# Router logits as fp32 products, one w1 scaling on ScalarE, and a new order of side work in a gated cross-attention and mixture-of-experts kernel

**Profile.** How to read it: one execution, slowest core, us unless ns; L and a number is a source line. 1 busy time by engine, 2 the same in 40 slices (tenths; PEclk the granted TensorE clock), 3 DMA queues, 4 the chain that set the end, 5 groups by cost and what they waited for, 6 DMA issues and landing times.

```text
span 826.1 us, 22790 instructions
## 1 busy us (share of the span) xinstructions
PE 721.2 (87%) x7172; PEld 586.0 (71%) x7173; DVE 621.2 (75%) x1519; ACT 439.2 (53%) x873; POOL 374.8 (45%) x339
## 2 busy tenths in 40 slices
PE   3799989898988986656879899999999999999993
PEld 1367767666666665444668789877898989999983
DVE  3488898989898988885588877656777777777771
ACT  3388878788888874743634233333333333333330
POOL 4264656979697878405053233211213422233332
PEclk9699999999999998757999999999999999999997
DMA  7533526373727172655253232222265323233322
GB/s 181 140 82 119 143 83 168 110 192 100 204 84 205 48 206 97 186 171 171 81 169 66 41 52 47 50 35 41 35 185 115 54 48 51 42 47 51 51 27 27
DMA packets 67567, 82.71 MB, mean 100 GB/s; under 512 B 7072, under 2 KB 61600, under 8 KB 67296
## 3 DMA queue, kind: packets, MB, share of 16 engines
q1 hardware_dynamic: 53968, 63.44, 27.7%
q0 software_dynamic: 13520, 18.23, 13.0%
HBM read 44.25 MB, written 29.00 MB: 89 GB/s over the span
## 4 chain that ended last, share of the span: by engine, by line
PE 60%; DVE 17%; ACT 7%; DMA 6%; issue 6%; POOL 2%; DVEq 1%; SPq 0%; ACTq 0%; POOLq 0%
PE psum L945 52%; PE psum L1029 4%; DVE arena L1388 3%; DVE neg_max L1515 2%; PE psum L969 2%; DMA stage<-in_w2T 2%; DMA rows_r<-expert_rows 2%; ACT arena L816 2%; PE psum L1094 1%; DVE arena L1415 1%; DVE late L1561 1%; DMA acc_rows<-v_y,y_idx 1%; ACT rows_w L786 1%; DVE v_z L1544 1%; ACT rows_b L786 1%
## 5 line engine op out<-in xcount | busy, mean ns | idle before, releaser
L945 PE MATMUL psum<-v_z,w_hi 128*128 128x256 f16 (+1 forms) x1280 | 205.3, 266 | 10.4 <-ACT late L882 6.2
L945 PE MATMUL psum<-arena,late 128*128 x1728 | 196.1, 274 | 7.2 <-DVE v_y L1587 2.7
L882 ACT ACTIVATE late<-psum,b_s 128x256 f32<-128x256 f32 (+1 forms) x320 | 124.5, 452 | 146.5 <-PE psum L945 146.0
L945 PEld LDWEIGHTS psum<-arena,late 128*128 128x128 f16 x1728 | 169.4, 98 | 28.3 <-issue 8.1
L945 PE MATMUL psum<-v_z,w_lo 128*128 128x256 f16 (+1 forms) x640 | 169.5, 265 | 0.0
L945 PEld LDWEIGHTS psum<-v_z,w_hi 128*128 x1280 | 115.7, 99 | 32.2 <-issue 12.5
L729 POOL DMA_INDIRECT out<-v_y,y_idx x40 | 63.9, 1597 | 147.4 <-DVE v_y L1587 105.8
L729 POOL DMA_INDIRECT acc_rows<-v_y,y_idx x32 | 51.8, 1618 | 158.4 <-DVE v_y L1587 141.5
L816 ACT ACTIVATE arena<-psum,neg_max 128x512 f32<-128x512 f32 x128 | 88.7, 693 | 30.9 <-DVE neg_max L1515 30.3
L1561 DVE TENSOR_TENSOR late<-late 128x512 f16<-128x512 f32 x144 | 99.3, 693 | 4.7
L1388 DVE TENSOR_TENSOR arena<-psum,arena 128x512 f16<-128x512 f32 x128 | 87.3, 682 | 11.0 <-ACT arena L830 10.8
(11 more groups left out here) (229 smaller groups left out, 1154.2 us busy)
## 6 DMA issues: line engine op xcount, KB each, us to landing
arena<-arena SPq DMA_DIRECT2D x96, 128.0 KB, 2.4
rows_r<-expert_rows SPq DMA_DIRECT2D x32, 260.0 KB
stage<-in_w1T SPq DMA_DIRECT2D x16, 512.0 KB
stage<-in_w2T SPq DMA_DIRECT2D x16, 512.0 KB
arena<-in_x SPq DMA_DIRECT2D x8, 512.0 KB, 4.3
late<-in_x SPq DMA_DIRECT2D x8, 512.0 KB, 5.1
acc_rows<-late SPq DMA_DIRECT2D x8, 512.0 KB, 2.9
arena<-in_ctxT SPq DMA_DIRECT2D x8, 384.0 KB, 5.5
```

What stands on the lines that cost most here:

```text
L882: last = act.activation(hid[:, m, cols], bank_h[m][:, cols], ACT.Gelu, bias=b1_s[:, bass.ds(e * HC + 2 * m + i, 1)], scale=1.0 / W_SCALE)
L945: last = pe.matmul(dst, a, b_, start=start and i == 0, stop=stop and i == len(pairs) - 1)
```

**Starting point.**

| quantity | value |
|---|---|
| median of 3 runs | 830.94 us (828.13 to 831.98) |
| profiled execution: time / span | 827.84 us / 826.1 us |
| TensorE matmul (PE) busy | 721.2 us, 87% |
| VectorE (DVE) busy | 621.2 us, 75% |
| ScalarE (ACT) busy | 439.2 us, 53% |
| GpSimd (POOL) busy | 374.8 us, 45% |
| mean granted TensorE clock | 0.948 |

**Task.**

```python
x = x + tanh(g_xattn[0]) * (attention(layernorm(x), ctx) @ Wo.T + bo)
xf = layernorm(x)
logits = _ln(xf, router_ln_scale, router_ln_bias) @ router_w.T + router_b     # (T, 8)
topw, topi = top_k(softmax(logits), 2);  topw /= topw.sum()
h = gelu(_ln(xf, ls_e, lb_e) @ W1_e.T + B1_e);  y_e = h @ W2_e.T + B2_e       # W1_e 1024 x 256
x = x + tanh(g_ffn[0]) * sum_e gate_e * y_e
```

**Patch.** The turned z is stored once, as fp32, in place of a high and a low part (ScalarE wrote a high part and a copy, GpSimd the low part). The logits are made of 8 fp32 products in place of 24 float16 ones. One of the two w1 scalings of a batch goes from GpSimd to ScalarE. The logits step moves from unit 12 to 11, prefix from 15.5 to 15, the routing steps and the exponential of the gap move with them, and ScalarE's w1 high parts move from units 4 and 5 to 5 and 6. GpSimd's low parts of z fall away, so that in its list the scale of x and the scatter stand directly behind the w1 low parts. The rest of the diff is the numbering of the steps, since turned x and turned z now signal separately.

```diff
-        UNIT_OF = {..., "zT0": 9.5, "zT1": 10, "v0": 10.5, "v1": 11.5, "logits": 12, "prefix": 15.5}
+        UNIT_OF = {..., "zT0": 9.5, "zT1": 10, "v0": 10.5, "logits": 11, "v1": 11.5, "prefix": 15}
-        AT = {..., "gap": 14, "w1_high": (4, 5), ...}
+        AT = {..., "gap": 13, "w1_scale": 4, "w1_high": (5, 6), ...}
-        ROUTE = {(12, 3): (0, 1, 2, 3, 4, 5), (13, 0): (6,), (13, 1): (7,), (13, 3): (8, 9, 10, 11), (14, 2): (12,),
-                 (14, 3): (13,), (15, 0): (14,), (15, 1): (15, 16)}
+        ROUTE = {(11, 3): (0, 1, 2), (12, 0): (3, 4), (12, 1): (5, 6, 7), (13, 0): (8, 9), (13, 1): (10, 11), (14, 1): (12, 13, 14),
+                 (15, 0): (15, 16)}
# GpSimd, one batch
-                w1_scale(b * 2, 0)
-                w1_scale(b * 2 + 1, 1)
+                w1_scale(b * 2)
...
-                for step in steps_of(b):
-                    if step.kind == "zT":
-                        turned_low(step)
                 if b + X_AHEAD < B:
                     scale_of_x(b + X_AHEAD)
# ScalarE, side step
-                if step.turned:
-                    act.activation({"xT": xT_hi, "zT": zrT_hi}[step.kind][:, c, :], src, ACT.Copy).then_inc(turned_hi, 1)
+                if step.kind == "xT":
+                    act.activation(xT_hi[:, c, :], src, ACT.Copy).then_inc(turned_hi, 1)
                     wait(act, turned_lo, step.k - 1)
-                    act.activation(turned[step.half], src, ACT.Copy).then_inc(turned_copied, 1)
+                    act.activation(turned[c], src, ACT.Copy).then_inc(turned_copied, 1)
+                elif step.kind == "zT":
+                    act.activation(zrT[:, c, :], src, ACT.Copy).then_inc(zT_copied, 1)
# ScalarE, in a unit
+                    if u == AT["gap"] and not first:
+                        gap(b - 1)
...
+                        if s == 1 and u == (0 if final else AT["w1_scale"]):
+                            act.wait_ge(stage_in[1], b * 16 + 16)
+                            act.activation(stage[1][:, :], stage[1][:, :], ACT.Copy, scale=W_SCALE).then_inc(stage_scaled[1], 1)
# TensorE, logits
-                        pairs = []
-                        for k in range(DC):
-                            pairs += three(zrT_hi[:, k, toks], zrT_lo[:, k, toks], rw_hi[:, k, :], rw_lo[:, k, :])
-                        last = products(dst[:, j * E:(j + 1) * E], pairs)
+                        last = products(dst[:, j * E:(j + 1) * E], [(zrT[:, k, toks], rw_sc[:, k, :]) for k in range(DC)])
# VectorE, setup and the steps behind the last batch
-            v.tensor_copy(rw_hi[:, :, :], rw_sc[:, :, :]).then_inc(dve, 1)
...
-            finish("zT0", "zT1")
```

More of the change, by code:

```diff
@@ L132, in build @@
         oT_lo = late[:, 3584:4096].bitcast(F16).rearrange("p (c s) -> p c s", c=DC)
-        zrT_hi = late[:, 4096:4608].bitcast(F16).rearrange("p (c s) -> p c s", c=DC)
-        zrT_lo = late[:, 4608:5120].bitcast(F16).rearrange("p (c s) -> p c s", c=DC)
+        zrT = late[:, 4096:5120].rearrange("p (c s) -> p c s", c=DC)
         x2 = late[:, 5120:6144].rearrange("p (j d) -> p j d", j=NT_TOK)
@@ L169, in build @@
         rw_raw, rw_sc = sb("rw_raw", [P, DC, E]), sb("rw_sc", [P, DC, E])
-        rw_hi, rw_lo = sb("rw_hi", [P, DC, E], F16), sb("rw_lo", [P, DC, E], F16)
         rbias = sb("rbias", [P, E])
@@ L227, in build @@
         turned_hi, turned_copied, turned_lo = sem("turned_hi"), sem("turned_copied"), sem("turned_lo")
+        zT_copied = sem("zT_copied")
         score_mm, max_done, exp_done = sem("score_mm"), sem("max_done"), sem("exp_done")
@@ L239, in build @@
         rows_ready, rows_sent = sem("rows_ready"), sem("rows_sent")
-        stage_scaled, stage_hi, stage_lo = sem("stage_scaled"), sem("stage_hi"), sem("stage_lo")
+        stage_scaled, stage_hi, stage_lo = [sem(f"stage_scaled{i}") for i in range(2)], sem("stage_hi"), sem("stage_lo")
         w2_hi_done, w2_lo_done = sem("w2_hi_done"), sem("w2_lo_done")
@@ L256, in build @@
         UNIT_OF = {"oT0": 1, "oT1": 1.5, "xT0": 2, "out0": 2.5, "xT1": 3, "out1": 3.5, "k0": 5, "k1": 6, "q0": 7, "q1": 8,
-                   "zT0": 9.5, "zT1": 10, "v0": 10.5, "v1": 11.5, "logits": 12, "prefix": 15.5}
+                   "zT0": 9.5, "zT1": 10, "v0": 10.5, "logits": 11, "v1": 11.5, "prefix": 15}
         BOTH = list(UNIT_OF)
-        AT = {"ctx_high": 0, "z_norm": (7, 7, 8, 8), "gap": 14, "w1_high": (4, 5), "x_stats": (6, 7, 8, 9), "x_norm": (13, 13, 14, 14),
+        AT = {"ctx_high": 0, "z_norm": (7, 7, 8, 8), "gap": 13, "w1_scale": 4, "w1_high": (5, 6), "x_stats": (6, 7, 8, 9), "x_norm": (13, 13, 14, 14),
@@ L262, in build @@
               "z_stats": (3, 3, 4, 4), "o_norm": (5, 9, 14)}
         X_AHEAD = 2
-        ROUTE = {(12, 3): (0, 1, 2, 3, 4, 5), (13, 0): (6,), (13, 1): (7,), (13, 3): (8, 9, 10, 11), (14, 2): (12,),
-                 (14, 3): (13,), (15, 0): (14,), (15, 1): (15, 16)}
+        ROUTE = {(11, 3): (0, 1, 2), (12, 0): (3, 4), (12, 1): (5, 6, 7), (13, 0): (8, 9), (13, 1): (10, 11), (14, 1): (12, 13, 14),
+                 (15, 0): (15, 16)}
         NEEDS = {"q0": "xT1", "logits": "zT1", "out0": "oT1"}
-        TURNED = ("xT", "zT")
@@ L273, in build, with __init__ @@
-        TURNED_STEPS, OWN_STEPS = 4 * B - 2, 12 * B + 2
+        TURNED_STEPS, OWN_STEPS = 2 * B, 12 * B
+        FREED_BY = {"xT": turned_copied, "zT": zT_copied}
+        READY_BY = {"xT": turned_lo, "zT": zT_copied}
         class Step:
-            def __init__(self, name, turned, bank, n, k, hi, bank_before, needs):
+            def __init__(self, name, bank, n, k, hi, bank_before, needs):
                 self.taken = int(UNIT_OF[name])
                 self.name, self.unit, self.bank, self.n, self.k, self.hi = name, UNIT_OF[name], bank, n, k, hi
-                self.turned = turned
@@ L284, in __init__, with numbered @@
                 self.kind, self.half = name.rstrip("01"), int(name[-1]) if name[-1].isdigit() else 0
                 self.bank_before, self.needs = bank_before, needs
-        def numbered(names, n0, turned0, own0, hi0, kinds=TURNED):
-            steps, turned, own, hi, at = [], turned0, own0, hi0, {}
+        def numbered(names, n0, own0, hi0, xT0, zT0):
+            steps, hi, at = [], hi0, {}
+            count = {"xT": xT0, "zT": zT0, "own": own0}
             for i, name in enumerate(names):
-                is_turned = name.rstrip("01") in kinds
+                kind = name.rstrip("01")
+                of = kind if kind in FREED_BY else "own"
@@ L293, in numbered @@
                 before = steps[i - 2] if i > 1 else None
[L294 to L299, removed]
@@ L300, in numbered @@
-            return steps
-        FIRST = numbered(["k0", "k1", "xT0", "xT1", "q0", "q1", "v0", "v1"], 0, 0, 0, 0)
-        LAST = {step.name: step for step in numbered(POST, 16 * B - 8, TURNED_STEPS, OWN_STEPS - 8, 8 * B - 2, ())}
+                bank_before = (FREED_BY.get(before.kind, side_done), before.k + 1) if before else (side_done, own0 - 1 + i)
+                at[name] = (READY_BY.get(kind, side_done), count[of] + 1)
+                steps.append(Step(name, i % 2, n0 + i, count[of], hi, bank_before, at.get(NEEDS.get(name))))
@@ L307, in steps_of @@
+                count[of] += 1
+                hi += kind in ("oT", "k", "q", "v")
+            return steps
+        FIRST = numbered(["k0", "k1", "xT0", "xT1", "q0", "q1", "v0", "v1"], 0, 0, 0, 0, 0)
+        LAST = {step.name: step for step in numbered(POST, 16 * B - 8, OWN_STEPS - 6, 8 * B - 2, TURNED_STEPS, 2 * B - 2)}
         def steps_of(b):
-            if isinstance(b, int) and b == 0:
-                return numbered(PRE, 8, 2, 6, 6)
-            names = POST if isinstance(b, int) and b == B - 1 else BOTH
@@ L313, in steps_of @@
-            return numbered(names, b * 16, b * 4, b * 12, b * 8 + 4)
+            if b == 0:
+                return numbered(PRE, 8, 6, 6, 2, 0)
+            return numbered(POST if b == B - 1 else BOTH, b * 16, b * 12, b * 8 + 4, b * 2 + 2, b * 2 - 2)
         def wait(eng, s, n):
@@ L647, in w1_low, with w1_scale @@
                 pool.tensor_tensor(w1_lo[:, cols], stage[s][:, :], w1_hi[:, cols], ALU.subtract).then_inc(stage_lo, 1)
-            def w1_scale(n, s):
-                pool.wait_ge(stage_in[s], (n // 2 + 1) * 16)
-                pool.tensor_scalar(stage[s][:, :], stage[s][:, :], W_SCALE, None, ALU.mult).then_inc(stage_scaled, 1)
+            def w1_scale(n):
+                pool.wait_ge(stage_in[0], (n // 2 + 1) * 16)
+                pool.tensor_scalar(stage[0][:, :], stage[0][:, :], W_SCALE, None, ALU.mult).then_inc(stage_scaled[0], 1)
             def scatter(b):
@@ L664, in turned_low @@
             def turned_low(step):
-                dst_hi, dst_lo = {"xT": (xT_hi, xT_lo), "zT": (zrT_hi, zrT_lo)}[step.kind]
                 pool.wait_ge(turned_hi, step.k + 1)
                 pool.wait_ge(turned_copied, step.k + 1)
```

(44 more changed lines are left out.)

**Forecast.** It took TensorE to bound the routing units from 216 to 222 us and VectorE from 222 to 234 us. Its terms, -2 + 1 - 1.5 - 1, were taken as near -3 us: 828 us, range 818 to 838.

**Effect.** Change in run time: +1.7%.

The changed kernel takes 842.78 us (median of 4 runs, 841.31 to 846.69), against 829.54 us for the kernel before beside it: a ratio of 1.0171, 95% interval 1.0117 to 1.0225. It is slower by about 13 us, outside the forecast range and on the other side of it.

What follows compares the result with a forecast made beforehand.

Steps and rivals of the forecast that it cites:

- TensorE limits until unit 12 and VectorE behind it: Routing units: TensorE busy all 6.00 us from 216 to 222 us, then VectorE 11.42 of 12.00 us; logits at the border.
- sized the fp32 products: Logits on TensorE: eight fp32 products, 16 records, about 1.7 us against 0.59 us, so 1.1 us more per batch.
- seven routing steps of about 0.2 us leave VectorE's stretch: Last units of a batch: logits one unit earlier let these steps leave VectorE's busy stretch, about 1.4 us less.
- net of -0.3 us a batch: Seven batches carrying routing: dearer logits on TensorE against routing steps leaving VectorE's stretch, some -2 us over seven.
- ScalarE's crowding by the w1 scaling: ScalarE, units 4 to 6, ahead of the z rows: one added scaling may take 0.3 us a batch back; summed as +1.
- The strongest way to the other side: Each batch: fp32 logits cost 1.1 us, ScalarE's crowded units 0.8 us, routing gives nothing back: 13 us less 2.5, so 841 us.
- one-time terms: Gains outside the per-batch net: about 1.5 us from GpSimd's queue in the last batch, about 1 us at the last turned z.
- the one for the last batch: GpSimd's nearly gapless queue before the scale of z, which the rows of z wait for: about 1.5 us comes back.
- 1 us less, for two VectorE subtractions: The last turned z: two VectorE subtractions fall away, about 1 us less.

**Why the prediction was wrong.**

**What happened.** The change made the kernel 13 us slower because of the places to which it moved the router's steps. There ready work stands in an engine's list behind an item that is not ready, and the dearer logits stand ahead of work that two engines wait for. With the logits, prefix, routing steps and gap put back to their old places, and the fp32 products and everything else kept, the kernel took 830.18 us, 0.9997 of the kernel before (0.9968 to 1.0025). The whole loss of a regular batch is in its last units, 10 to 15, where the routing runs: 39.5 us a batch before, 42.7 after, 39.6 to 39.7 with the old places. TensorE's granted clock does not explain it: over two of the batches it was 1.00 throughout, and they took as long as those in which it fell.

**How the places cost 3.2 us a batch.** Three parts were taken away, the second on top of the first and the third by itself, each read in regular batches of the trace:
- The exponential of the gap (the difference of a token's two best logits) was put ahead of the rows of x in ScalarE's list, and stood 2.21 us for a late routing step, with the next softmax exponential behind it. Put behind the rows, it gave back 1.0 us (42.7 to 41.7).
- Three ready routing steps stood behind VectorE's 2.13 us wait for v1. Run in that wait they gave back another 0.6 us (41.7 to 41.1).
- The fp32 logits take 1.85 us of TensorE for 0.59. At the new place they stand ahead of v1, the half of the value projection that ScalarE and VectorE take next, and delay all three engines. With 8 float16 products of 0.34 us there in their place, 1.51 us less of TensorE, the period was 1.2 us shorter (42.7 to 41.5). With v1 put ahead of the fp32 logits instead it was 0.8 us shorter (41.9). At the old place the same 1.85 us, with all the rest of the change, left the period only 0.1 to 0.2 us above that of the kernel before.

The three bullets add up to 2.8 of 3.2 us if they don't overlap, which no run with all three tested. The third takes away more than the change had added (1.51 us for 1.26), and no run had 24 float16 products at the new place, so its share of the loss may be smaller. Unit 14, 0.4 us longer with the prefix sums at 15, was not tried apart.

**The forecast, step by step.** The forecast read rightly that in the kernel before TensorE limits until unit 12 and VectorE behind it, and sized the fp32 products nearly rightly: 1.7 us and 16 records in the trace forecast, 1.85 us and 16 records measured. The Trainium skill, "TensorE: Matmul & The Clock Gate", section "Weight-path perf modes — Fast Weight Load (FWL) and DoubleRow", says that the fast weight load is on for 128 weights of a type that is not fp32. The trace agrees in kind: a weight load of the logits took 96 ns in float16 and 192 ns in fp32, and the 24 float16 products ran 25 ns apart (0.59 us), the 8 fp32 ones 0.22 us apart. But each fp32 product also leaves two records, and no run here parts the one from the other.

The step that failed was "seven routing steps of about 0.2 us leave VectorE's stretch: about 1.4 us less". It counted busy time and moved it as if it could fill any idle time of the engine. VectorE did get 2.13 us of idle time in unit 11, but it was a wait for v1 at the head of its list, and the first routing step, whose logits were ready at 227.2 us, started at 229.93. The Trainium skill, "PSUM — Partial Sum Buffer", section "Engine vs sequencer instructions", says that the queues of ScalarE, VectorE and GpSimd are strict FIFO, so that each runs its instructions in the order of its list; the trace agrees, with those 2.7 us. Units 10, 12 and 15 did get shorter, by 0.1, 0.7 and 0.3 us, while unit 11 grew by 2.7 us, unit 13 by 1.1 and unit 14 by 0.4. So the forecast's net of -0.3 us a batch (1.1 us more for the logits less the 1.4) was +3.2: over batches 1 to 6, +20.4 us.

The exponential of the gap moved by one unit and across the rows of x; that was in the diff, and the forecast gave it no term. Put back behind the rows alone, it measured 1.0 us a batch. The forecast's sum was also not kept to: its terms make -3.5 us and not -3, and it took 1 us for ScalarE's crowding by the w1 scaling, where its own 0.3 us a batch over seven batches make 2. Neither matters against a miss of 15 us. The strongest way to the other side was put at 841 us, close to the 842.8 measured, but for half the wrong reason: it took the full fp32 cost, nothing back for the routing, and 0.8 us of crowding of ScalarE. Units 4 to 9, where ScalarE's extra work lies, did not grow; only some 0.3 us moved from unit 7 to unit 6. That the number is close is luck: the waits behind it were not in it.

Of the one-time terms, the one for the last batch held in sign: 1.5 us less was forecast there for the scaling that GpSimd no longer does, and the batch took 49.1 us for 54.9. In the kernel before ScalarE stood 1.72 us there for GpSimd's scaling, and the granted clock of TensorE over the last batch also rose from 0.71 to 0.78, so the share of the scaling isn't known; five other kernels with the same split of the scaling took 48.9 to 50.5 us, at clocks of 0.75 to 0.81. The start was 3.0 us shorter, but between 0.9 us shorter and 0.8 us longer in those five, so most of it was that execution's. Behind the last batch the forecast had 1 us less, for two VectorE subtractions that fall away, and the time was 1.9 us longer: one expert tile, with the last logits in it, took 19.1 us for 16.6, at a clock of 0.86 for 1.00. No run took that apart.

**What to carry to other kernels.**

In a kernel of in-order lists, busy time is not a currency: before counting a step as moved into an engine's idle time, look at which item that engine is waiting for, and whether the step stands ahead of it or behind. In this kernel a short operation that waits on another engine did better behind the work of its unit that needs nothing from there (1.0 us a batch). An operation that got dearer on one engine costs what the place gives: 1.51 us of TensorE were worth 1.2 us a batch where TensorE was full, and 1.26 us more cost at most 0.2 us one unit later, where VectorE was.

**What the runs showed of the hardware.**

An fp32 product with a 128x128 stationary operand and 8 columns took 0.23 us at a granted clock of 1.00 (8 products in 1.85 us), two records each. The same products in float16 took 0.34 us for all 8, start to the modelled end. So three float16 products for one in fp32, at 25 ns each, were the cheaper form by three times at this shape (0.59 us for 1.85 us).

Regular batches repeat to within 0.2 us in a trace, while whole executions of one kernel spread over 7.7 us (824.5 to 832.2 for the run with the old places). A difference of 0.6 us a batch was plain in one trace, where the totals of two executions could hide it.

Between batches of one execution TensorE's granted clock differed and the time did not: units 14 and 15 took 4.80 us at a mean granted clock of 1.00 and 4.80 us at 0.64, with TensorE busy 3.87 and 4.80 us of it. VectorE was busy 4.55 and 4.56 us of those 4.80.
